# Moving precision-split passes between VectorE, ScalarE and GpSimd in a two-phase attention kernel

### Which function is being tuned?

```python
def _gn(v, G=32, eps=1e-5):
    ...
def _L0_conv_ref(img, ...):
    qkv = einsum('bcxy,oc->boxy', img, w_qkv)
    q, k, v = split(qkv, 3, axis=1)
    k = softmax(k, axis=-1)
    context = einsum('ndm,nem->nde', k, v)
    content_out = einsum('nde,ndm->nem', context, q)
    Sx = einsum('ndxy,xid->nixy', q4, Px)
    Yh = einsum('nixy,neiy->nexy', Sx, v4)
    Yh = (Yh - mean) * rsqrt(var + BN_EPS) * gamma + beta   # mean, var over all images, x and y
    Sy = einsum('ndxy,yid->nixy', q4, Py)
    rel_pos_out = einsum('nixy,nexi->nexy', Sy, Yh)
    out = content_out + rel_pos_out
    return einsum('bcxy,oc->boxy', out, w_out) + b_out
x = x + _L0_conv_ref(_gn(x), ...)
```

### What does the change do?

In the first phase ScalarE casts both channel chunks of each piece of x. Pieces 0 to 2 keep their places; the last piece is cast after item `sx 0` of hp 3 and subtracted at `sx 2`, where both were at the last q and yh items before it. In the second phase GpSimd takes the two low halves of quarter 2 of each hp 2. For each hp 3 the high and low halves of quarter 2 move from items `ro 6` and `ro 7` of hp 2 to `ro 0` of hp 3 itself, and both halves of quarter 3 to `ro 1`. The counts that TensorE and the DMA queue wait for follow (`lows`).

```diff
@@ -354,6 +354,10 @@
 
             def x_piece(c, j):
                 return x_f[:, c, j * XC:j * XC + XC].rearrange("p (x g y) -> p g x y", g=2, y=HALF)
+
+
+            SPLIT_X_HI = {("q", HP - 1, 1): 0, ("q", HP - 1, 3): 1, ("q", HP - 1, 5): 2, ("sx", HP - 1, 0): 3}
+            SPLIT_X_LO = {("yh", HP - 2, 1): 0, ("yh", HP - 2, 3): 1, ("yh", HP - 2, 5): 2, ("sx", HP - 1, 2): 3}
 
             def first_piece(c, j):
@@ -567,9 +571,10 @@
             @block.scalar
             def _(act):
                 def split_x(nth, piece):
-                    act.wait_ge(x_norm, nth * 8 + piece * CC + 1)
-                    act.activation(x_hi[:, 0, :, piece * XR:piece * XR + XR, :], x_piece(0, piece),
-                                   ACT.Copy).then_inc(x_hi_a, 1)
+                    for c, done in enumerate((x_hi_a, x_hi_b)):
+                        act.wait_ge(x_norm, nth * 8 + piece * CC + c + 1)
+                        act.activation(x_hi[:, c, :, piece * XR:piece * XR + XR, :], x_piece(c, piece),
+                                       ACT.Copy).then_inc(done, 1)
 
                 def split_first(j):
                     for c, done in enumerate((x_hi_a, x_hi_b)):
@@ -621,8 +626,8 @@
                                 act.wait_ge(ctx_done, b * HP + (h + 1))
                                 s = slice(8 * c4, 8 * c4 + 8)
                                 act.activation(p_hi[:, s, :], k_f[:, h % 2, s, :], ACT.Copy).then_inc(p_hi_done, 1)
-                        if kind == "q" and hp == HP - 1 and i % 2 == 1 and order is not final_turn:
-                            split_x(b + 1, i // 2)
+                        if order is not final_turn and (kind, hp, i) in SPLIT_X_HI:
+                            split_x(b + 1, SPLIT_X_HI[kind, hp, i])
                         if order is first_turn and (kind, hp) == ("kv", 0) and i in (1, 4):
                             split_first(2 if i == 1 else 3)
@@ -711,8 +716,7 @@
 
                 def split_x(nth, j):
                     s = slice(j * XR, j * XR + XR)
-                    dve.wait_ge(x_norm, nth * 8 + (CC * j + 2))
-                    dve.tensor_copy(x_hi[:, 1, :, s, :], x_piece(1, j)).then_inc(x_hi_b, 1)
+                    dve.wait_ge(x_norm, nth * 8 + (CC * j + 1))
                     dve.wait_ge(x_hi_a, nth * NXC + (j + 1))
                     dve.tensor_tensor(x_lo[:, 0, :, s, :], x_piece(0, j), x_hi[:, 0, :, s, :],
                                       ALU.subtract).then_inc(x_lo_done, 1)
@@ -814,8 +818,8 @@
                                 gn_channels(b + 1)
                             if (h, j) == (2, 10) and order is not final_turn:
                                 gn_scale(b + 1)
-                        if kind == "yh" and hp == HP - 2 and i % 2 == 1 and order is not final_turn:
-                            split_x(b + 1, i // 2)
+                        if order is not final_turn and (kind, hp, i) in SPLIT_X_LO:
+                            split_x(b + 1, SPLIT_X_LO[kind, hp, i])
                     if order is final_turn:
                         context_out(dve, b * HP + (HP - 1))
@@ -932,9 +936,17 @@
 
         SPLITS = {("ro", 2): ((0, 0),), ("ro", 3): ((0, 1),), ("ro", 4): ((1, 0),), ("ro", 5): ((1, 1),),
                   ("ro", 6): ((2, 0),), ("ro", 7): ((2, 1),)}
+
         LAST_SPLIT = {("ro", 0): ((3, 0),), ("ro", 1): ((3, 1),)}
-
-        LO_DVE = 2 * (YC - 1)
+        LAST_SPLITS = {("ro", 0): ((2, 0), (2, 1)), ("ro", 1): ((3, 0), (3, 1))}
+
+        def on_pool(hp, c):
+            return c == YC - 1 or (hp == 2 and c == YC - 2)
+
+        def lows(pool, t, c=0):
+
+            pieces = [(k % HP, d) for k in range(t) for d in range(YC)] + [(t % HP, d) for d in range(c)]
+            return 2 * sum(on_pool(*piece) == pool for piece in pieces)
 
         def splits(b, order, kind, hp, i):
@@ -942,9 +954,10 @@
             if order is first_turn2 and hp == 0:
                 out += [(b * HP, 0, c, h) for c, h in FIRST_SPLITS.get((kind, i), ())]
             elif kind == "ro":
-                out += [(b * HP + hp, hp, c, h) for c, h in LAST_SPLIT.get((kind, i), ())]
+                out += [(b * HP + hp, hp, c, h) for c, h in (LAST_SPLITS if hp == HP - 1 else LAST_SPLIT).get((kind, i), ())]
             if kind == "ro" and (order is not final_turn2 or hp + 1 < HP):
-                out += [(b * HP + hp + 1, (hp + 1) % HP, c, h) for c, h in SPLITS.get((kind, i), ())]
+                out += [(b * HP + hp + 1, (hp + 1) % HP, c, h) for c, h in SPLITS.get((kind, i), ())
+                        if not (hp + 1 == HP - 1 and c == 2)]
             return out
 
         with ExitStack() as p2, nc.Block() as block:
@@ -1038,8 +1051,8 @@
                             if i in (3, 5) and more:
 
                                 if i == 3:
-                                    sp.wait_ge(yb_lo_done, (b * HP + (hp + 1)) * LO_DVE)
-                                    sp.wait_ge(yb_lo_pool, (b * HP + (hp + 1)) * 2)
+                                    sp.wait_ge(yb_lo_done, lows(False, b * HP + hp + 1))
+                                    sp.wait_ge(yb_lo_pool, lows(True, b * HP + hp + 1))
                                 load_y(sp, b, hp + 2, range(2 * i - 6, 2 * i - 2))
                             if i == RO - 1 and more:
                                 load_context(b, hp + 2)
@@ -1098,10 +1111,10 @@
                                 pe.wait_ge(freed, evacuated2(b, ("sy", hp, SY - 1)))
                             if i % 2 == 1:
                                 continue
-                            if i < RO - 2:
-                                pe.wait_ge(yb_lo_done, t * LO_DVE + (i + 2))
+                            if on_pool(hp, i // 2):
+                                pe.wait_ge(yb_lo_pool, lows(True, t, i // 2 + 1))
                             else:
-                                pe.wait_ge(yb_lo_pool, t * 2 + 2)
+                                pe.wait_ge(yb_lo_done, lows(False, t, i // 2 + 1))
                             pe.wait_ge(freed, at2(b, (kind, hp, i)) + 2)
                             banks = (r, (r + 1) % BANKS2)
@@ -1271,7 +1284,7 @@
                             dve.scalar_tensor_tensor(x_res[:, i % XS, :], src, factors[:, 2:3],
                                                      x_res[:, i % XS, :], ALU.mult, ALU.add).then_inc(freed, 1)
                         for piece in splits(b, order, kind, hp, i):
-                            if piece[2] < YC - 1:
+                            if not on_pool(piece[1], piece[2]):
                                 split_piece(*piece)
 
                 turns2(dve, turn)
@@ -1293,31 +1306,33 @@
                         pool.tensor_tensor(yy, yy, y_add[:, :].unsqueeze(2).to_broadcast([P, DK, XY]),
                                            ALU.add).then_inc(y_norm, 1)
 
-                def split_last(t, hp, passes):
-
-                    c = YC - 1
+                def split_last(t, passes):
+
+                    hp = t % HP
                     pool.wait_ge(y_norm, passes)
-                    s = slice(c * XA, YC * XA)
-                    for h in range(2):
-                        own = slice(h * 64, h * 64 + 64)
-                        pool.wait_ge(yb_hi_done, t * (2 * YC) + (2 * c + h + 1))
-                        pool.tensor_tensor(yb_lo[own, s, h, :, :],
-                                           y_f[own, hp % 2, :, c * XY:(c + 1) * XY].rearrange("p e (a x) -> p a e x", x=YB),
-                                           yb_hi[own, s, h, :, :], ALU.subtract).then_inc(yb_lo_pool, 1)
-                        pool.wait_ge(yb_lo_pool, t * 2 + (h + 1))
+                    for c in range(YC):
+                        if on_pool(hp, c):
+                            s = slice(c * XA, (c + 1) * XA)
+                            for h in range(2):
+                                own = slice(h * 64, h * 64 + 64)
+                                pool.wait_ge(yb_hi_done, t * (2 * YC) + (2 * c + h + 1))
+                                pool.tensor_tensor(yb_lo[own, s, h, :, :],
+                                                   y_f[own, hp % 2, :, c * XY:(c + 1) * XY].rearrange("p e (a x) -> p a e x", x=YB),
+                                                   yb_hi[own, s, h, :, :], ALU.subtract).then_inc(yb_lo_pool, 1)
+                                pool.wait_ge(yb_lo_pool, lows(True, t, c) + h + 1)
 
                 normalise(0, 0, range(DVE_NORM[0]))
                 pool.wait_ge(y_norm, 2 * DVE_NORM[0])
                 pool.sem_inc(y_norm, 2 * len(DVE_NORM))
-                split_last(0, 0, 2 * YC)
+                split_last(0, 2 * YC)
                 for t in range(1, NT):
                     b, hp = t // HP, t % HP
 
                     normalise(b, hp, range(2))
                     if t > 1:
-                        split_last(t - 1, (hp - 1) % HP, t * (2 * YC) + 4)
+                        split_last(t - 1, t * (2 * YC) + 4)
                     normalise(b, hp, range(2, YC))
```

(2 more changed lines are left out.)

### What did one profiled run look like?

How to read it: one execution, slowest core, us unless ns; L and a number is a source line. 1 busy time by engine, 2 the same in 40 slices (tenths; PEclk the granted TensorE clock), 3 DMA queues, 4 the chain that set the end, 5 groups by cost and what they waited for, 6 DMA issues and landing times. The chain is left out here.

```text
span 2907.0 us, 119666 instructions
## 1 busy us (share of the span) xinstructions
PE 2596.9 (89%) x54900; PEld 2105.4 (72%) x54900; DVE 2017.8 (69%) x3126; ACT 1689.4 (58%) x2984; POOL 1402.7 (48%) x617
## 2 busy tenths in 40 slices
PE   4899999899899999999999996689899898989897
PEld 3787787787687787787777785667676767666674
DVE  7577677677667667667667655787677768677774
ACT  3655655655555565565565564566565656566563
POOL 0424424424434344334344343776766767676761
PEclk9999999999999999999999998799999999999999
DMA  2423523522532542532544335577768777777763
GB/s 99 128 72 82 156 62 88 144 68 75 141 83 68 132 99 69 141 90 68 127 104 119 94 87 121 133 196 194 186 179 229 177 207 172 214 194 197 187 172 109
DMA packets 448615, 382.35 MB, mean 132 GB/s; under 512 B 307312, under 2 KB 374128, under 8 KB 448112
## 3 DMA queue, kind: packets, MB, share of 16 engines
q1 hardware_dynamic: 429680, 341.14, 46.7%
q10 hardware_dynamic: 18432, 33.56, 3.2%
HBM read 205.79 MB, written 168.82 MB: 129 GB/s over the span
## 5 line engine op out<-in xcount | busy, mean ns | idle before, releaser
L843 POOL TENSOR_TENSOR k_f<-k_f,negmax 128x1024 f32<-128x1024 f32 x128 | 303.3, 2397 | 858.7 <-DVE negmax L810 858.7
L456 PE MATMUL bank<-w_hi,x_hi 128*128 128x256 f16 x2048 | 572.0, 279 | 11.0 <-DVE x_lo L735 7.7
L456 PE MATMUL bank<-w_hi,x_lo 128*128 128x256 f16 x2048 | 565.4, 276 | 3.8 <-issue 3.8
L456 PE MATMUL bank<-w_lo,x_hi 128*128 128x256 f16 x2048 | 566.2, 276 | 0.0
L1290 POOL TENSOR_TENSOR x_f<-x_f,ones 128x1024 f32<-128x1024 f32 x127 | 287.2, 2261 | 227.7 <-DMA x_f<-y_scratch 223.2
L1242 DVE TENSOR_TENSOR yb_lo<-x_f,yb_hi 64x1024 f16<-64x1024 f32 x192 | 367.5, 1914 | 31.8 <-ACT yb_hi L1156 28.8
L750 DVE TENSOR_TENSOR v_lo<-bank,v_hi 128x256 f16<-128x256 f32 x512 | 214.0, 421 | 249.5 <-ACT v_hi L598 246.7
L597 ACT ACTIVATE k_f<-bank 128x256 f32<-128x256 f32 x512 | 200.5, 392 | 289.1 <-PE bank L456 287.6
L456 PEld LDWEIGHTS bank<-w_hi,x_hi 128*128 128x128 f16 x2048 | 297.0, 145 | 22.5 <-issue 15.0
L456 PEld LDWEIGHTS bank<-w_lo,x_hi 128*128 128x128 f16 x2048 | 299.7, 146 | 2.3
L456 PEld LDWEIGHTS bank<-w_hi,x_lo 128*128 128x128 f16 x2048 | 297.5, 145 | 2.6
(11 more groups left out here) (152 smaller groups left out, 8312.7 us busy)
## 6 DMA issues: line engine op xcount, KB each, us to landing
y_scratch<-yst SPq DMA_DIRECT2D x256, 256.0 KB, 4.7
x_f<-y_scratch SPq DMA_DIRECT2D x256, 256.0 KB, 6.3
q<-q_scratch SPq DMA_DIRECT2D x256, 256.0 KB, 4.9
x_f<-x SPq DMA_DIRECT2D x64, 512.0 KB, 5.8
q_scratch<-q_hi SPq DMA_DIRECT2D x128, 256.0 KB
q_scratch<-q_lo SPq DMA_DIRECT2D x128, 256.0 KB
x_res<-x SPq DMA_DIRECT2D x128, 256.0 KB, 6.1
out<-x_res ACTq DMA_DIRECT2D x128, 256.0 KB, 4.2
```

The lines of the kernel that those rows point to most:

```text
L456: mm = pe.matmul(outs, lhs[a], rhs[m], start=first and n == 0, stop=last and n == 2, **kw)
L843: pool.tensor_tensor(kk, kk, negmax[:, :].unsqueeze(1).to_broadcast([P, 8, P]), ALU.add).then_inc(shifted, 1)
```

### How long did it take before?

| what | value |
|---|---|
| median of 3 runs | 2915.45 us (2914.46 to 2922.74) |
| profiled execution | 2908.83 us, span 2907.0 us |
| busy over the span: PE, DVE, ACT, POOL | 89%, 69%, 58%, 48% |
| 100 to 1850 us: PE, DVE, ACT, POOL busy | 1601.16, 1176.27, 1018.98, 668.91 of 1750 us |
| 1960 to 2880 us: PE, DVE, ACT, POOL busy | 840.80, 679.50, 553.14, 625.40 of 920 us |
| low half of Yh: VectorE, 2100 to 2340 us | 1206 / 2077 / 2948 ns (min / median / max) |
| low half of Yh: GpSimd, the same stretch | 2127 / 2154 / 3028 ns |
| cast of a piece of x: ScalarE; VectorE | 1040 / 1048 / 1049 ns; 676 / 1217 / 2178 ns |
| subtraction for a piece of x: VectorE; GpSimd | 1211 / 1220 / 3385 ns; 3042 / 3047 / 3111 ns |

### What happened to the run time?

Slower: a run takes 0.71% more time than it did.

The changed kernel takes 2935.20 us (median of 4 runs, 2933.83 to 2938.18) against 2914.95 us before: ratio 1.0071, 95% interval 1.0043 to 1.0098. It is slower by 0.7%, about 20 us. The forecast was 2912 us, 2894 to 2930.

A forecast was written before the change was run, and what follows sets the result against it. TensorE was taken to set the time, with short waits for VectorE. Second phase 3 or 4 us gained, 0 to 1 us an image against for GpSimd, first phase nothing: about 3 us less, 2912 us, range 2894 to 2930.

The forecast's parts named there:

- that the first item of the next image would start where it did, within 1 us, and so nothing for 7 images: First phase, next image's first k and v item: its start unchanged within 1 us, so nothing for 7 images.
- booked at 1.2 us or more: First phase, VectorE behind the third Sx bank: the low part of x's last piece takes 1.2 us or more.
- the chain ahead of Sx starts 1 to 2 us earlier with both casts on ScalarE: First phase, the chain behind Sx's late low parts: casts on ScalarE let it begin 1 to 2 us earlier.
- the second phase gives next to nothing: Second phase: Sy low-part waits, 53.2 us in 12, stay behind quarters 0 and 1 on VectorE; little leaves the path.
- The 3 or 4 us booked for it: Second phase, next pair's output low part and first projection: 0.5 us gained for each of 7 images.
- The named way to the other side: Last quarter of x late, GpSimd's quarter 2 stalling TensorE: 1.5 us each for 7 images, 2936 us; slower by over 0.3%: 0.23.

### Why was the prediction wrong?

The forecast was a change within 0.3%, 3 us less; the kernel became 0.7% slower, 2935.20 us against 2914.95.

**Main cause.** The last quarter of the next image's x was moved in among the PSUM banks of Sx, the product of q with a position table, at each image's last pair of heads. The next image's first k and v projection starts later and runs at a lower clock for it. Two casts of x to its float16 high part (1.99 us) stand on ScalarE ahead of its copy of the second Sx bank. The subtraction that makes x's low part (1.78 us) stands on VectorE behind the third bank's low part, and the projection waits for it: 15.6 us in seven waits, where the kernel before had none there. All of TensorE's idle time between the last pair's `negmax` copy (which comes once in each pair of heads and serves as a mark) and the projection rose from 42.1 to 54.4 us over the seven images. The projection starts 1.3 to 1.4 us later in six of seven images and 1.7 us in the other (9.6 us in sum), and the 10 us behind its start run at a mean granted clock of 0.76 instead of 0.95 (13.5 us more lost). The seven stretches from that mark to the next pair's grew from 401.7 to 424.5 us. With the first phase's part of the change alone the kernel took 2931.48 us beside 2913.65 before; with the whole change but the last piece back in its old place it took 2915.13 beside 2917.8.

**The step that failed: that the first item of the next image would start where it did, within 1 us, and so nothing for 7 images.** Two parts of it fell. The start was mis-sized: 9.6 us in sum instead of none, because the subtraction was booked at 1.2 us or more and took 1.78, and because the third bank's low part, held by the casts, begins 18.0 us behind the mark (930.16 - 912.19) although the chain ahead of them had gained 1.5 us. And the sum had no term for the clock, the larger part, 13.5 us. It priced a wait by its length and took the work behind it at its old speed. That the clock's part hangs on the stop just ahead was shown by ten overwritten matmuls put into each wait for `x_lo`: the clock behind it rose from 0.76 to 0.90 and the stretches shrank by 6.2 us with more work on TensorE. The Trainium skill, page "TensorE: Matmul & The Clock Gate", section "HAM oscillation — how this bites in real kernels", states that waits in a loop can throttle the array each time and that a throttled time costs half of itself. The seven windows agree: matmuls of 256 columns start 0.21 us apart at the low level and 0.11 at the high one.

What is open is the rest of that run. Its median was 2914.22 us, some 17 us below the 2931.48 of the first phase's part alone, and only 6.2 us of that is located.

**Right: the chain ahead of Sx starts 1 to 2 us earlier with both casts on ScalarE.** ScalarE's exponential behind GpSimd's third shift began 12.0 us behind the mark before (911.14 - 899.14) and 10.5 after (922.70 - 912.19), and VectorE's first low part of Sx 15.7 us behind it before (914.88 - 899.14) and 13.1 after (925.32 - 912.19). The prediction put this at nothing in the sum, and little came of it. With the last piece in its old place the profile's row for that wait fell from 22.6 us to 2.2, but the row of the same matmuls' stops without a named releaser rose from 42.6 to 63.3; all of TensorE's idle time in the seven stretches fell by 4.9 us, and the stretches shrank by 4.2.

**Right in outcome: the second phase gives next to nothing.** TensorE waits at the first items that sum content and position, in the last two pairs of heads, for the low parts of Sy (q times the other position table), behind passes that the change leaves on VectorE. That wait is still 46.2 us in 14 waits, 53.2 in 12 before, with 13.2 us of stops without a named releaser beside it where 1.4 stood before. The second phase's part alone gave a ratio of 1.0013 (0.9988 to 1.0038). The 3 or 4 us booked for it lie at the edge of that interval and are not shown.

**The named way to the other side** (the last quarter of x late and GpSimd's added passes stalling TensorE, 1.5 us each per image, 2936 us) met the time and half of the mechanism. The late quarter was real, with 1.4 us an image up to the projection's start. The stall on GpSimd was not what filled the other half: with the second phase's part alone nothing that can be measured was lost. The clock filled it. That the total came near 2936 us is luck.

### What carries over to other kernels?

When work is moved in front of a tensor stage, count not only how long TensorE waits, but read the granted clock of the 10 us behind the wait too: busy time stays at 100% there and hides it. Read all of an engine's idle time in a stretch, and not one row of its list of waits: here a row fell by 20.4 us and the idle time by 4.9. Work for a later stage that is pushed into a chain of bank evacuations sits on that chain on every engine it touches; here undoing either half, the two casts between the banks (ratio back to 0.9999) or the subtraction behind the third (1.0022), undid most of the loss. Taking passes off a busy engine pays only if they stand ahead of what others wait for: VectorE's busy time fell from 2017.8 to 1942.5 us here, and the passes taken off it in the second phase brought nothing that could be measured.

### What did the runs show of the hardware?

- Stops of TensorE of at most 3.05 us each were followed by a clock of 1.2 GHz in all seven stretches after the change, and the 10 us behind lost 17.1 us in sum, against 3.6 before. Neither the number of stops nor their sum settles the clock behind them. In the 11 us up to the projection's first matmul, the second image had three stops after the change, 4.6 us in all (1.72, 2.17 and 0.75), and a clock of 0.85 behind. With the subtraction one Sx bank earlier the fourth image had five, 6.5 us in all (1.66, 1.86, 0.76, 0.46 and 1.73), and a clock of 1.00. What decides between them is open.
- Overwritten matmuls in a wait can pay: 70 of them took 424.5 us of stretches to 418.3.
- GpSimd's subtraction for a piece of x, 128x1024, took 3048 ns in the median before, where it starts together with VectorE's subtraction of the same piece, and 2124 ns after the change, where the two overlap less or not at all; VectorE's own rose from 1219 to 1607 ns. The Trainium skill, page "GPSIMD Engine Reference", section "Key points", states that GpSimd shares its SBUF interfaces with VectorE and contends with instructions of two SBUF inputs; GpSimd's two medians agree with that, and no run here isolated it.
